# Second attention's keys spread by ScalarE instead of Pool, one semaphore for spent score tiles, and a later output product, in an eight-layer cross-attention kernel

## The chip, the cores and the metric

The kernel runs on one core of a Trainium2 chip. Its time is the device time of one execution in microseconds; lower is better. The core has five engines with instruction queues of their own: TensorE (PE, with its weight loads shown apart as PEld), VectorE (DVE), ScalarE (ACT), Pool (GpSimd) and SyncE (SP), which issues the loads and stores. Each engine works through its queue in order and waits on semaphores that other engines raise.

## The reference, cut to what matters

Eight layers run one after the other on x (32 sequences of 64 positions, 128 features) with a context of the same shape: four times cross-attention and a feed-forward layer, each added to x. The change touches the layers named 1 (an output product only), 2 and 3:

```
x = x + L1_xattn(layernorm(x), ctx)     # one head, 128 features
x = x + L1_ffn(layernorm(x))            # 8 experts, top 2, two iterations
x = x + L2_xattn(layernorm(x), ctx)     # 16 heads of 8 features, full softmax
x = x + L2_ffn(layernorm(x))
x = x + L3_xattn(layernorm(x), ctx)     # 16 heads of 8, a window term and a top-64 cut
x = x + L3_ffn(layernorm(x))

# attention with 16 heads (both late ones)
q = (x @ Wq.T + bq) / sqrt(8);  k = ctx @ Wk.T + bk;  v = ctx @ Wv.T + bv
out = softmax(q k^T [+ mask]) v @ Wo.T + bo
```

## The kernel before, in words

x stays in the core's memory as 16 tiles of 128 rows (two sequences of 64). The work of the engines is written as lists, one for each engine, of (kind, tile) pairs; a list is played in order, and each kind issues a few instructions with their waits. A first section runs layer 0 and most of layer 1's attention tile by tile (the "front" jobs). A second section runs the expert layer in four chunks of 512 rows and two iterations, with the attention's late tiles 12 to 15 put in between (LATE_TILES, `with_late`). The second attention (n = 2 in `attention`, the page's name for layer 2's) begins inside the last turns of the expert layer (PE_END, ACT_END, DVE_END, POOL_END) and goes on in the lists ATT_PE, ATT_ACT, ATT_DVE and ATT_POOL: step by step, each kind works on the tile that lies its lag behind the step. The third attention (n = 3) uses the same functions, in lists that also hold the second half of layer 2's feed-forward and the last layer (LATE_PE, LATE_ACT, LATE_DVE, LATE_POOL).

One tile of these attentions goes through: "lnt0" (layernormed rows transposed, L639, kept by ScalarE, L649), "qk" on TensorE (in n = 2 keys L2042, then queries L2044, one bank of the accumulator memory), "qk" on ScalarE (keys with their bias to kT2, L2089; queries scaled to qT2, L2090, which frees the bank), "km" on Pool (L2157: the keys copied four times, each copy multiplied by a column that is one on the features of one of four heads and zero elsewhere, so that one matmul gives the scores of four heads), "s" on TensorE (mask L1974, then scores L1984, into banks 0 to 3), "max" on VectorE (L2109), "s" on VectorE (L2119: scores less maximum), "s" on ScalarE (exponentials, L2096), "t" (transposes, L2014; kept by ScalarE, L2082), "av" (L2033), division on VectorE (L2128, L2141), "ot" and "out" (L2006, L2020), "add" and "stats" on VectorE, "tail" and "bias" on Pool (L517, L520, L620) and "tail" on VectorE (L526). The third attention forms its keys ahead, by ScalarE, with `keep_keys` (L1929), so it has no "km".

The order of the steps: in the second attention TensorE plays s, lnt, v, ot, t, out, av, qk, lnt0 in each step, and ScalarE lnt, v, ot, t, qk, lnt0, s. With the lags, "t" of a step takes the tile whose exponentials ScalarE took at the end of the step before.

The eight banks have two counters each, `full` and `free`. `fill` makes TensorE wait until the bank's last reader has raised `free`; `filled` waits for TensorE; `stored` waits until the bank has been read. In the score banks it is VectorE's L2119 that frees bank 0; VectorE then waits for that write itself and raises `free` of banks 1 to 3 one by one (L2124).

In the expert layer, banks of the small jobs are given in rotation, by the place of a job in TensorE's order:

```
for i, x in enumerate(pe_order + a2_pe):
    ...
        k = END_BANKS.get((job, n), ATT_BANKS.get(job)) if i >= turning else len(small_jobs) % BANKS
```

`with_late` puts jobs of a late front tile behind named jobs of a turn: "pt", "att" (attended values, L883, to which VectorE adds bias and input, L1085) and "ou" (the output product, L900, added to x by VectorE in "add2"). For a turn of the first iteration TensorE's order is: H0, H1, pt, mask products A0, B0, att, H2, A1, H3, B1, A2, B2, AB, then "ou", H s (the shared expert's hidden product), F of the chunk before (three banks: L1584 and two of L1588), the beta products (L1557, L1561). VectorE's "add2" comes behind mask A2, before B2 and AB.

Of the kernel before, what the change touches and what calls it, by code (L numbers as in the profile page):

```python
# [23 lines left out]
ALU = mybir.AluOpType  # L24
# [124 lines left out]
def build(nc, A, out, stop=99):  # L149
    banks = Banks()  # L150
    ctx = ExitStack()
    with ctx:
# [102 lines left out]
        def ps(k, n=512, m=0):  # L255
            return psum[:, k, m:m + n]
# [1025 lines left out]
        def of_prev(kind):  # L1282
# [11 lines left out]
                   ("max", 1), ("s", 1), ("own", 5), of_prev("Z"), of_last("G"), ("apply", 5), of_last("Z")]  # L1294
        POOL_END = [("root", 0), ("root", 1), ("own", 0), ("own", 1), ("root", 2), ("root", 3), ("own", 2), ("own", 3), ("root", 4), ("own", 4), ("km", 0), ("km", 1),
                    ("km", 2), ("root", 5), ("own", 5), ("km", 3)]
        END_BANKS = {("ha1A", PREV): 7, ("ha1B", PREV): 5, ("f21", PREV): 4, ("hh1", LAST): 5, ("f110", LAST): 6, ("f111", LAST): 7,
# [4 lines left out]
        ATT_DVE = [("own", 0), ("max", 4), ("tail", 8), ("add", 7), ("s", 4), ("rsum", 6), ("stats", 7), ("av", 6), ("apply", 0)]  # L1302
        ATT_POOL = [("root", 0), ("km", 2), ("tail", 7), ("bias", 8), ("own", 1)]
        ATT_LAST = 9
# [86 lines left out]
        def with_late(order, new, engine):  # L1391

            n = LATE_TILES.get(new)
            if n is None:
                return order
            old = n - 1
            of_old = next((x[1:3] for x in order if x[0] == "F"), (0, 0))
            at = {"pe": [(("H", 1), "pt", old), (("H", 2) if new[1] else ("M", "B0"), "att", old), (("F", *of_old, None) if new[1] else ("M", "AB"), "ou", old), (("B", BETA), "l2", old),
                         (("X", BETA), "qk", n), (("G", *of_old, None) if new[1] == 0 else ("B", GATE), "as", n)],
                  "act": [(("H", 1), "pt", old), (("F", *of_old, None), "l2", old), (("C", BETA), "qk", n)],  # L1400
                  "dve": [(("M", "B0" if new[1] else "A0"), "att", old), (("M", "A2"), "add2", old), (("M", "AB"), "apply2", old), (("clamp", None), "as", n),
                          (("U", None), "p", n)]}[engine]
            if new == (2, 0):
                moves = {"pe": [(("R", 3, 0, None), ("X", *new, BETA)), (("L", 3, 0, None), ("ha", *of_old, None))], "act": [(("R", 3, 0, None), ("C", *new, BETA))], "dve": []}[engine]
                for x, after in moves:
                    order.remove(x)
                    order.insert(order.index(after) + 1, x)
            order = put(order, new, [x for x in at if x[2] < TILES])
            if engine == "act" and n < TILES:
                order = [("D", *new, n) if x == ("D", *new, None) else x for x in order]  # L1410
            return order
# [465 lines left out]
        def sp_load_later(sp):  # L1877
# [22 lines left out]
            sclA[:, :, :].rearrange("p h d -> p (h d)"), prjB[:, :, :].rearrange("p h d -> p (h d)"), ctx_tok[:, :], w1f[:, 0:B * S])]  # L1900
        bk3 = sb("bk3", [P, QUAD])
        v3_built = sem("v3_built")
        ahead = {}
# [39 lines left out]
        def attention(n, before, bias, own=None):  # L1943
# [15 lines left out]
            max2 = carve(2 * H2).rearrange("p (u h) -> p u h", u=2)  # L1959
            kT2 = carve(2 * P).rearrange("p (u k) -> p u k", u=2) if late else None  # L1960
            assert used["n"] <= (24 * C1 if late else ARENA - (2 * 2 * HALF * 18 + HALF + QUAD)), used
            spread, maxed, exped, inverted = (sem(f"a{n}_{x}") for x in ("spread", "max", "exp", "rsum"))

            def on_pe(pe, kind, n_tile):
# [4 lines left out]
                if kind == "s":  # L1969
                    u = t.n % 2  # L1970
                    for i in (0, 2, 1, 3):
                        r = slice(i // 2 * S, (i // 2 + 1) * S)
                        fill(pe, a, f"s{i}", t)
                        nc.tensor.matmul(ps(a.bank(f"s{i}", t), QUAD * S), twiceb[r, :], m23b[r, n - 2, 0:QUAD * S], start=True, stop=False)  # L1974
                    stored(pe, a, "qk", t)
                    if n == 3:
                        kept(pe, "K", t)
                    else:
                        pe.wait_ge(spread, t.times(1, 1))
                    keys = km3[t.n // TC][:, t.n % TC, :, :, :] if n == 3 else km[:, u, :, :, :]  # L1980
# [67 lines left out]
            def on_act(act, kind, n_tile):  # L2048
# [34 lines left out]
                if kind == "qk":  # L2083
                    u, k = t.n % 2, a.bank("qk", t)
                    filled(act, a, "qk", t)
                    if t.n >= 2:
                        filled(act, a, "s3", t - 2)
                    if n == 2:
                        nc.scalar.activation(kT2[:, u, :], ps(k, P, P), ACT.Identity, bias=vec("a2_bk"))  # L2089
                    nc.scalar.activation(qT2[:, u, :], ps(k, P), ACT.Identity, bias=bqs[:, n - 1:n], scale=DH2 ** -0.5).then_inc(free[k], 1)  # L2090
                if kind == "lnt0":
                    before.store(act, t)
                if kind == "s":
                    for i in range(4):
                        stored(act, a, f"s{i}", t)
                    nc.scalar.activation(e2[:, t.n % 2, :, :], e2[:, t.n % 2, :, :], ACT.Exp).then_inc(exped, 1)  # L2096

            def on_dve(dve, kind, n_tile):
# [15 lines left out]
                if kind == "s":  # L2114
                    u = t.n % 2
                    if t.n >= 2:
# [3 lines left out]
                                            max2[:, u, :].rearrange("p (a h) -> p a h", h=QUAD).unsqueeze(3).to_broadcast((P, 4, QUAD, S)), ALU.subtract) \  # L2120
                        .then_inc(free[0], 1)
                    stored(dve, a, "s0", t)
                    for i in range(1, 4):
                        dve.sem_inc(free[i], 1)  # L2124
                if kind == "rsum":
# [20 lines left out]
            def on_pool(pool, kind, n_tile):  # L2146
                t = At(n_tile)
                if kind == "root":
                    before.root(pool, t)
                if kind == "km":  # L2150
                    u = t.n % 2
                    stored(pool, a, "qk", t)
                    if t.n == 0:
                        pool.wait_ge(a_half, 2 * (n - 1))
                    if t.n >= 2:
                        filled(pool, a, "s3", t - 2)
                    pool.tensor_tensor(km[:, u, :, :, :], kT2[:, u, :].rearrange("p (b k) -> p b k", b=2).unsqueeze(2).to_broadcast((P, 2, QUAD, S)),  # L2157
                                       head4.unsqueeze(1).unsqueeze(3).to_broadcast((P, 2, QUAD, S)), ALU.mult).then_inc(spread, 1)
                if kind == "tail":
# [11 lines left out]
            def dve_build(dve):  # L2171
# [5 lines left out]
                dve.wait_ge(a_half, 2)  # L2177
                nc.vector.tensor_scalar(bk3[:, :], head4, vec("a3_bk"), None, ALU.mult).then_inc(a_half, 1)
                nc.vector.tensor_copy(Vx.rearrange("p u g (r c) -> p (u g) r c", c=9)[:, :, :, DH2],
                                      mat(const, CONST, "half").unsqueeze(1).to_broadcast((P, 4 * HALF, 2))).then_inc(a_built, 2)  # L2180
# [634 lines left out]
```

## Time and profile before

| | |
|---|---|
| median of three runs | 864.5 us (860.74 to 865.0) |
| the profiled execution | 864.41 us, span 862.3 us |
| TensorE busy, granted clock | 94%, 0.995 of full speed |
| VectorE, ScalarE, Pool busy | 73%, 66%, 33% |
| second attention | about 610 to 700 us of the span |
| third attention | about 738 to 830 us |

The span is what the profiler saw from the first to the last instruction; the execution's own time is 2.1 us longer. TensorE's busy time is modelled, with pipelined matmuls overlapping, so a full row does not mean that no wait is left. Pool's times are rough.

### The profile page before, as it was taken

What the parts mean: (1) busy time and instruction counts of PE and PEld (TensorE: products, weight loads), DVE (VectorE), ACT (ScalarE), POOL (GpSimd) and SP (SyncE); (2) the same over time, 40 slices, a digit from 0 to 9 for tenths busy, and PEclk for the clock granted to TensorE, in tenths of its full rate; (3) what the DMA queues carried; (4) which work ended last, traced back from release to release, by engine and by line L of the source; (5) the groups of instructions that cost most, each with busy time, mean ns of one, the idle gap of its engine ahead of it and who ended that gap; (6) DMA issues with size and microseconds to landing.
All of it is one profiled execution on the core that took longest, in us unless ns stands there. A gap on an engine that the chain in (4) does not pass through costs nothing.

```text
span 862.3 us, 20490 instructions
## 1 busy us (share of the span) xinstructions
PE 814.8 (94%) x7364; PEld 569.8 (66%) x7364; DVE 630.6 (73%) x1587; ACT 566.0 (66%) x1597; POOL 287.1 (33%) x587
## 2 busy tenths in 40 slices
PE   8999999999999999999999899999899989899986
PEld 8887888888889986644444444444466755676652
DVE  5677777677776665676785847765989867889876
ACT  3666667767777766786546466456467779777664
POOL 4355445444454443210000000002156620334455
PEclk9999999999999999999999999999999999999999
DMA  8700000000000000000000000000000000000000
GB/s 335 162 2 2 1 2 2 2 2 1 2 1 2 2 1 2 1 1 0 1 1 0 1 1 0 1 0 1 1 28 3 4 3 1 3 3 3 3 15 37
DMA packets 7887, 13.54 MB, mean 16 GB/s; under 512 B 4342, under 2 KB 5100, under 8 KB 7532
## 3 DMA queue, kind: packets, MB, share of 16 engines
q1 hardware_dynamic: 7788, 12.24, 4.5%
q8 instruction: 60, 0.98, 0.5%
q14 instruction: 39, 0.32, 0.1%
HBM read 11.19 MB, written 1.05 MB: 14 GB/s over the span
## 4 chain that ended last, share of the span: by engine, by line
PE 60%; DVE 17%; POOL 10%; issue 6%; ACT 6%; DMA 1%; DVEq 0%; POOLq 0%; SPq 0%; ACTq 0%
PE psum L1561 10%; PE psum L772 6%; POOL rstd L520 4%; PE psum L812 4%; PE psum L755 3%; DVE arena L2119 3%; PE psum L1547 3%; PE psum L764 3%; POOL arena L1100 2%; PE psum L1570 2%; DVE negmax L1010 2%; PE psum L840 2%; PE psum L2014 2%; PE psum L790 2%; ACT arena L910 2%
## 5 line engine op out<-in xcount | busy, mean ns | idle before, releaser
L517 POOL TENSOR_TENSOR ve<-mv,epsv 128x1 f32<-128x1 f32 x176 | 36.3, 206 | 459.0 <-DVE mv L512 459.0
L1561 PE MATMUL psum<-arena,w1f 128*128 128x512 f32 x240 | 109.5, 592 | 0.0
L520 POOL TENSOR_TENSOR rstd<-ve,epsv 128x1 f32<-128x1 f32 x176 | 101.4, 576 | 13.8
L910 ACT ACTIVATE arena<-psum,negmax 128x128 f32<-128x128 f32 x256 | 90.6, 408 | 22.1 <-DVE negmax L1010 22.1
L1561 PEld LDWEIGHTS psum<-arena,w1f 128*128 128x128 f32 x240 | 45.5, 190 | 48.9 <-issue 45.0
L1100 POOL TENSOR_TENSOR arena<-arena,rsum 128x512 f32<-128x512 f32 x64 | 65.2, 1039 | 5.6 <-DVE rsum L1016 5.6
L910 ACT ACTIVATION_READ_ACCUMULATOR arena<-psum,negmax 128x1 f32 x256 | 63.4, 248 | 0.0
L1010 DVE TENSOR_REDUCE negmax<-psum 128x8 f32<-128x1024 f32 x32 | 39.2, 1225 | 32.9 <-PE psum L812 32.9
L755 PE MATMUL psum<-arena,sclA 128*128 128x128 f32 x512 | 62.5, 275 | 0.1
L772 PE MATMUL psum<-arena 128*128 128x512 f32 x128 | 61.3, 598 | 0.7 <-DVE arena L1005 0.4
L840 PE MATMUL psum<-prjB,arena 128*128 128x128 f32 x512 | 59.9, 275 | 0.0
L755 PEld LDWEIGHTS psum<-arena,sclA 128*128 128x128 f32 x512 | 59.7, 192 | 0.3 <-ACT arena L964 0.3
L812 PE MATMUL psum<-arena 128*128 128x128 f32 x512 | 59.9, 275 | 0.0
L812 PEld LDWEIGHTS psum<-arena 128*128 128x128 f32 x512 | 58.7, 192 | 1.6 <-issue 1.4
L840 PEld LDWEIGHTS psum<-prjB,arena 128*128 128x128 f32 x512 | 58.5, 192 | 0.2 <-issue 0.2
L526 DVE TENSOR_SCALAR yln<-x_tok,mv,rstd 128x128 f32<-128x128 f32 x128 | 51.6, 415 | 8.9 <-POOL rstd L520 8.3
L649 ACT ACTIVATE lnT<-psum 128x128 f32<-128x128 f32 x96 | 26.1, 276 | 39.3 <-PE psum L639 38.4
L507 DVE BATCH_NORM_STATS2 st<-x_tok 128x6 f32<-128x128 f32 x128 | 36.5, 285 | 18.1 <-DVE arena L2119 5.0
L999 DVE COPY arena<-psum 128x512 f32<-128x512 f32 x64 | 42.6, 678 | 7.9 <-PE psum L755 7.8
L576 DVE TENSOR_TENSOR x_tok<-x_tok,psum 128x128 f32<-128x128 f32 x80 | 22.7, 283 | 30.8 <-PE psum L900 14.6
L2109 DVE TENSOR_REDUCE arena<-psum 128x16 f32<-128x1024 f32 x32 | 39.1, 1223 | 2.8 <-PE psum L1984 2.4
L2096 ACT ACTIVATE arena<-arena 128x1024 f32<-128x1024 f32 x32 | 33.9, 1059 | 9.0 <-DVEq L2124 8.9
(376 smaller groups left out, 1980.1 us busy)
## 6 DMA issues: line engine op xcount, KB each, us to landing
w<-in_w0qk SPq DMA_DIRECT2D x2, 512.0 KB, 5.0
w<-in_w0vo SPq DMA_DIRECT2D x1, 1024.0 KB, 7.6
cT<-in_cT SPq DMA_DIRECT2D x1, 1024.0 KB, 15.8
out<-x_tok SPq DMA_DIRECT2D x4, 256.0 KB, 2.2
rows<-in_rows SPq DMA_DIRECT2D x1, 836.0 KB, 13.1
x_tok<-in_x_tok SPq DMA_DIRECT2D x1, 768.0 KB, 9.8
ctx_tok<-in_ctx_tok SPq DMA_DIRECT2D x1, 768.0 KB, 11.0
wa<-in_wa SPq DMA_DIRECT2D x1, 768.0 KB, 17.1
```

Source lines behind the costliest of these rows:

```text
L520: pool.tensor_tensor(rstd[:, u, self.i:self.i + 1], ve[:, u, self.i:self.i + 1], epsv[:, 1:2], ALU.pow) \
L526: nc.vector.tensor_scalar(yln[:, u, self.i, :], src, mv[:, u, self.i, 0:1], rstd[:, u, self.i:self.i + 1], ALU.subtract, ALU.mult).then_in ...
L755: m = nc.tensor.matmul(ps(k, P, j * P), sclA[:, 4 * c + j, :], kvT[:, t.n % 2, :, S:P], start=True, stop=True)
L772: nc.tensor.matmul(ps(a0.bank(job, t)), kvk[:, t.n % 2, b, :], pT0[:, b, 4 * half:4 * half + 4, :], start=True, stop=True).then_inc(full[a ...
L812: m = nc.tensor.matmul(ps(a0.bank(job, t), P, j * P), q0T[:, u, b, h:h + 2, :].rearrange("p h q -> p (h q)"), kvT[:, u, b, :], start=True, ...
L840: m = nc.tensor.matmul(ps(a0.bank("out", t), D), u0T[:, u, h, :], prjB[:, h, :], start=h == 0, stop=h == H0 - 1)
L910: m = nc.scalar.activation(e0[:, b, g, :], ps(k, P, j * P), ACT.Exp, bias=negmax0[:, b, g:g + 1], accum_out=sum0[:, b, g:g + 1])
L999: nc.vector.tensor_copy(q0T[:, t.n % 2, :, 4 * c:4 * c + 4, :], ps(k).rearrange("p (h b q) -> p b h q", h=4, b=2)) \
L1010: nc.vector.tensor_reduce(negmax0[:, b, :], psum[:, 2 * b:2 * b + 2, :].rearrange("p a (g k) -> p (a g) k", g=4), AX.X, ALU.max, negate=Tr ...
L1100: pool.tensor_tensor(p0[:, b, g, :], e0[:, b, g, :], rsum0[:, b, g].unsqueeze(2).to_broadcast((P, 4, P)), ALU.mult).then_inc(a0_probs, 1)
L1561: nc.tensor.matmul(ps(k), w1("e2", j * 384 + arg * D, j * 384 + (arg + 1) * D), f1_Hm[:, n, 2 * j + i, :], start=False, stop=False)
L2109: nc.vector.tensor_reduce(max2[:, u, :], s, AX.X, ALU.max).then_inc(maxed, 1)
```

## The change

Four edits. First, in the second attention ScalarE writes the spread keys itself: four activations per tile out of the bank, each with a scale column (head4, one of four) and a bias column (the key bias times that column, bk2, formed once by VectorE); kT2, "km" and the semaphore `spread` are gone. Second, L2119 raises one new semaphore `spent`; TensorE waits on it before the next tile's scores (the banks' counters are used for tile 0 only), ScalarE waits on it before the exponentials, and VectorE raises the four banks' counters once, by 16, after the last tile. This holds for both late attentions. Third, "ou" of the late tiles is put behind F in every turn (before: in turns of the first iteration, front tiles 12 and 15, behind AB). Fourth, Pool's lists lose "km".

```diff
-            at = {"pe": [..., (("F", *of_old, None) if new[1] else ("M", "AB"), "ou", old), ...
+            at = {"pe": [..., (("F", *of_old, None), "ou", old), ...
...
-        ATT_POOL = [("root", 0), ("km", 2), ("tail", 7), ("bias", 8), ("own", 1)]
+        ATT_POOL = [("root", 0), ("tail", 7), ("bias", 8), ("own", 1)]
...
+        bk2 = sb("bk2", [P, QUAD])
...
                     for i in (0, 2, 1, 3):
                         r = slice(i // 2 * S, (i // 2 + 1) * S)
-                        fill(pe, a, f"s{i}", t)
+                        if t.n == 0:
+                            fill(pe, a, f"s{i}", t)
+                        else:
+                            pe.wait_ge(spent, t.n)
...
                     if n == 3:
                         kept(pe, "K", t)
-                    else:
-                        pe.wait_ge(spread, t.times(1, 1))
...
                     if n == 2:
-                        nc.scalar.activation(kT2[:, u, :], ps(k, P, P), ACT.Identity, bias=vec("a2_bk"))
+                        if t.n == 0:
+                            act.wait_ge(a_half, 4)
+                        for h in range(QUAD):
+                            nc.scalar.activation(km[:, u, :, h, :], ps(k, P, P).rearrange("p (b k) -> p b k", b=2), ACT.Identity,
+                                                 bias=bk2[:, h:h + 1], scale=head4[:, h:h + 1])
                     nc.scalar.activation(qT2[:, u, :], ps(k, P), ACT.Identity, bias=bqs[:, n - 1:n], scale=DH2 ** -0.5).then_inc(free[k], 1)
...
                 if kind == "s":
-                    for i in range(4):
-                        stored(act, a, f"s{i}", t)
+                    act.wait_ge(spent, t.times(1, 1))
...
-                        .then_inc(free[0], 1)
-                    stored(dve, a, "s0", t)
-                    for i in range(1, 4):
-                        dve.sem_inc(free[i], 1)
+                        .then_inc(spent, 1)
+                    if t.n == TILES - 1:
+                        dve.wait_ge(spent, TILES)
+                        for i in range(4):
+                            dve.sem_inc(free[i], TILES)
...
-                if kind == "km":
-                    u = t.n % 2
-                    stored(pool, a, "qk", t)
...
-                    pool.tensor_tensor(km[:, u, :, :, :], kT2[:, u, :]..., head4..., ALU.mult).then_inc(spread, 1)
...
+                nc.vector.tensor_scalar(bk2[:, :], head4, vec("a2_bk"), None, ALU.mult).then_inc(a_half, 1)
```

## Rows read from the trace of the kernel before

**Rows 1.** The page, part 1: busy us (share of the span) and instructions of each engine.
```profile
PE 814.8 (94%) x7364; PEld 569.8 (66%) x7364; DVE 630.6 (73%) x1587; ACT 566.0 (66%) x1597; POOL 287.1 (33%) x587
```

**Rows 2.** Busy time by stage: window and its length, busy us (instructions) by engine, clock, DMA.
```profile
655.00:660.00 5.00, 4.90 (x112) 3.60 (x110) 4.60 (x12) 3.77 (x12) 3.33 (x9) 1.00 0.01 3
...
760.00:780.00 20.00, 18.00 (x416) 13.67 (x403) 17.46 (x64) 14.29 (x33) 6.50 (x15) 1.00 0.01 3
```

**Rows 3.** Timeline, TensorE, second attention: start, us, instruction, count [idle before, releaser].
```profile
656.62 0.39 PE L2044 MATMUL psum<-lnT,wa 128*128 128x128 f32 x2
...
659.23 1.04 PE L2014 MATMUL psum<-const,arena 128*128 128x128 f32 x8
...
661.57 0.39 PE L2044 MATMUL psum<-lnT,wa 128*128 128x128 f32 x2
...
662.17 0.54 PE L1974 MATMUL psum<-m23b,twiceb 64*128 64x256 bf16 x4
```

**Rows 4.** The same timeline, VectorE.
```profile
658.25 0.62 DVE L526 TENSOR_SCALAR yln<-x_tok,mv,rstd 128x128 f32<-128x128 f32 x1
...
660.42 0.34 DVE L526 TENSOR_SCALAR yln<-x_tok,mv,rstd 128x128 f32<-128x128 f32 x1
...
660.89 1.22 DVE L2119 TENSOR_TENSOR arena<-psum,arena 128x1024 f32<-128x1024 f32 x1
```

**Rows 5.** The same timeline, ScalarE.
```profile
657.04 0.37 ACT L2089 ACTIVATE arena<-psum,vecs 128x128 f32<-128x128 f32 x1 [0.97 <-PE psum L2044]
657.31 0.36 ACT L2090 ACTIVATE arena<-psum,bqs 128x128 f32<-128x128 f32 x1
657.56 0.28 ACT L649 ACTIVATE lnT<-psum 128x128 f32<-128x128 f32 x1
657.71 1.07 ACT L2096 ACTIVATE arena<-arena 128x1024 f32<-128x1024 f32 x1
```

**Rows 6.** Timeline, TensorE, entry of the second attention, and tile 13's transposes.
```profile
614.87 0.69 PE L1984 MATMUL psum<-arena 32*64 32x256 f32 x16 [0.33 <-ACT arena L2090]
...
625.12 0.63 PE L2014 MATMUL psum<-const,arena 128*128 128x128 f32 x4 [0.29 <-ACT lnT L649]
...
630.09 1.09 PE L2014 MATMUL psum<-const,arena 128*128 128x128 f32 x8
...
688.61 1.04 PE L2014 MATMUL psum<-const,arena 128*128 128x128 f32 x8
```

**Rows 7.** Timeline, ScalarE, entry of the second attention.
```profile
612.82 0.37 ACT L2089 ACTIVATE arena<-psum,vecs 128x128 f32<-128x128 f32 x1 [1.53 <-PE psum L2044]
...
624.70 0.27 ACT L649 ACTIVATE lnT<-psum 128x128 f32<-128x128 f32 x1
...
627.96 1.07 ACT L2096 ACTIVATE arena<-arena 128x1024 f32<-128x1024 f32 x1
```

**Rows 8.** Timeline, Pool, second attention.
```profile
657.74 1.04 POOL L2157 TENSOR_TENSOR arena<-arena 128x512 f32<-128x512 f32 x1 [1.51 <-ACT arena L2090]
```

**Rows 9.** Timeline, ScalarE, layer 0: activations with a scale and a bias column.
```profile
102.97 0.45 ACT L962 ACTIVATE arena<-psum,vecs 128x128 f32<-128x128 f32 x1
103.31 0.46 ACT L964 ACTIVATE arena<-psum,vecs 128x128 f32<-128x128 f32 x1
```

**Rows 10.** Waits, 738 to 830 us: engine and line, what for: us, times, longest.
```profile
DVE st L507 <- DVE arena L2119: 4.6, 14, 0.3
```

**Rows 11.** The chain that ended last: first and last of nine.
```profile
749.47 1.23 DVE arena L2119
...
826.75 1.14 DVE arena L2119
```

**Rows 12.** Timeline, TensorE, expert layer: the output product of tiles 12 and 15.
```profile
382.82 0.46 PE L900 MATMUL psum<-wa,ctx_tok 128*128 128x128 f32 x2 [1.48 <-DVE ctx_tok L1085]
...
488.64 0.46 PE L900 MATMUL psum<-wa,ctx_tok 128*128 128x128 f32 x2 [1.85 <-DVE ctx_tok L1085]
```

**Rows 13.** Waits, 380 to 612 us.
```profile
DVE f_lb L1757 <- ACT arena L1648: 24.1, 6, 9.6
```

More of the change, by code:

```diff
@@ L1294, in build @@
                    ("max", 1), ("s", 1), ("own", 5), of_prev("Z"), of_last("G"), ("apply", 5), of_last("Z")]
-        POOL_END = [("root", 0), ("root", 1), ("own", 0), ("own", 1), ("root", 2), ("root", 3), ("own", 2), ("own", 3), ("root", 4), ("own", 4), ("km", 0), ("km", 1),
-                    ("km", 2), ("root", 5), ("own", 5), ("km", 3)]
+        POOL_END = [("root", 0), ("root", 1), ("own", 0), ("own", 1), ("root", 2), ("root", 3), ("own", 2), ("own", 3), ("root", 4), ("own", 4), ("root", 5), ("own", 5)]
         END_BANKS = {("ha1A", PREV): 7, ("ha1B", PREV): 5, ("f21", PREV): 4, ("hh1", LAST): 5, ("f110", LAST): 6, ("f111", LAST): 7,
@@ L1397, in with_late @@
             of_old = next((x[1:3] for x in order if x[0] == "F"), (0, 0))
-            at = {"pe": [(("H", 1), "pt", old), (("H", 2) if new[1] else ("M", "B0"), "att", old), (("F", *of_old, None) if new[1] else ("M", "AB"), "ou", old), (("B", BETA), "l2", old),
+            at = {"pe": [(("H", 1), "pt", old), (("H", 2) if new[1] else ("M", "B0"), "att", old), (("F", *of_old, None), "ou", old), (("B", BETA), "l2", old),
                          (("X", BETA), "qk", n), (("G", *of_old, None) if new[1] == 0 else ("B", GATE), "as", n)],
@@ L1959, in attention @@
             max2 = carve(2 * H2).rearrange("p (u h) -> p u h", u=2)
-            kT2 = carve(2 * P).rearrange("p (u k) -> p u k", u=2) if late else None
             assert used["n"] <= (24 * C1 if late else ARENA - (2 * 2 * HALF * 18 + HALF + QUAD)), used
-            spread, maxed, exped, inverted = (sem(f"a{n}_{x}") for x in ("spread", "max", "exp", "rsum"))
+            maxed, exped, inverted, spent = (sem(f"a{n}_{x}") for x in ("max", "exp", "rsum", "spent"))
             def on_pe(pe, kind, n_tile):
@@ L2149, in on_pool @@
                     before.root(pool, t)
-                if kind == "km":
-                    u = t.n % 2
-                    stored(pool, a, "qk", t)
[L2153 to L2158, printed above, removed]
                 if kind == "tail":
```

## The prediction

> **What bounds the kernel now.** I read the page first: TensorE is busy for 94% of the span [rows 1], so time is won or lost where TensorE waits or where a loop through the other engines is longer than its own work. The change touches three stretches: the second attention (about 610 to 700 us), two places of the expert layer before it, and the third attention (about 738 to 830 us). So I took a table by stage next. In a stretch of the second attention TensorE is busy 4.90 of 5.00 us, VectorE 4.60, ScalarE 3.77 and Pool 3.33 [rows 2]. ScalarE seems to have more than a microsecond to spare, but that average doesn't say when.
>
> The timelines do. One tile of the second attention takes some 4.95 us (queries at 656.62 and 661.57) [rows 3]. VectorE's subtraction (L2119), the last to read the scores, starts at 660.89 and lasts 1.22, and TensorE fills the score banks anew at 662.17 [rows 3, 4]. This loop (scores, transposes, output product, VectorE's add, VectorE's subtraction, scores again) sets the step now.
>
> There is a second loop. TensorE ends the queries (L2044) at 656.62 + 0.39 = 657.01; ScalarE starts on them at 657.04, after 0.97 idle, then stores one transposed tile and then takes the exponentials, in that order [rows 5]; the next transposes (L2014) on TensorE need those exponentials; and behind the transposes TensorE has the output product, the attended values and the next keys and queries. Its length: keys 0.27 + queries 0.25 + store 0.15 + exponentials 1.07 = 1.74 on ScalarE [rows 5], a hand-over to TensorE, from the transposes at 659.23 to the end of the queries 661.57 + 0.39 - 659.23 = 2.73 [rows 3], and 0.03 back. For the hand-over one row bears: transposes that waited for a ScalarE store, ended at 624.70 + 0.27 = 624.97, started at 625.12, 0.15 later [rows 6, 7]; between 0 and this I take 0.10. Sum 4.60. So this loop has only 0.35 to spare of the 4.95: the exponentials end at 657.71 + 1.07 = 658.78 and the transposes start at 659.23. ScalarE's 0.97 idle is a wait for queries inside this loop, not free time.
>
> **Keys spread by ScalarE.** Removed: Pool's multiplication, 16 of 1.04 us [rows 8], and one ScalarE activation of 128x128 with a bias column per tile, 0.27 from start to start [rows 5]. Added: four activations of 128x128 per tile, each with a bias column and a scale column. The trace has this very form at L962: 128x128 out of PSUM, both columns, same grouped output, 0.45 long and 0.34 from its start to the next instruction's [rows 9]. Four make 1.36, so ScalarE has 1.09 us more per tile, all of it between the queries' arrival and the exponentials. The second loop becomes 4.60 + 1.09 = 5.69 us, longer than 4.95. The bounds: 0.15 apiece (a store without columns, [rows 5]) gives 4.60 + 0.33 = 4.93, nothing lost; 0.45 apiece, no overlap at all, gives 6.13.
>
> "ScalarE: Activation LUTs" of the Trainium skill, section "What ACT_TABLE_LOAD costs", gives 186 ns + 0.833 ns per element, some 93 ns more per column operand, and 93 ns of overlap between neighbours: 386 ns from start to start here, an estimate by that page, where the row has 0.34. By the page the loop would be 5.87 and the total some 2 us higher; the row decides.
>
> How many steps: the transposes of tile 1 start at 630.09 and of tile 13 at 688.61 [rows 6], 58.5 us for twelve steps; tile 13's are the last behind key pieces, since the keys run two steps ahead of the scores. Twelve of 5.69 make 68.3, the first about 0.3 shorter (no output product yet). So +9.5.
>
> Before them comes the entry. The keys of tile 0 start at 612.82 [rows 7]; tile 1's keys and queries on TensorE need the same bank, so they come 1.09 later. The scores of tile 0, queued behind them, stood idle 0.33 before 614.87 [rows 6]; by the code the last thing that they waited for was Pool's multiplication, which is gone. So 1.09 - 0.33 = 0.76 stay. Tile 2's pieces delay the first transposes, which have slack only in their second half; I carry 0.9 to tile 3. Its pieces add 1.09 before the exponentials of tile 1, which now end at 627.96 + 1.07 = 629.03, with TensorE on at 630.09 [rows 6, 7]: 0.96 to spare after the hand-over. Left: 0.9 + 1.09 - 0.96 = 1.0. Second attention in all +10.5, between 0 (pieces at 0.15, the entry's loss against the freed VectorE) and +16 (pieces at 0.45).
>
> What Pool gives back: VectorE's normalisation beside the multiplication takes 0.62, against 0.34 elsewhere [rows 4, 8]. That frees 0.28 us of VectorE per tile, but VectorE is not in the loop that now decides, so I count nothing. It would count if the first loop still decided (a rival below).
>
> **One semaphore of spent tiles.** Before, VectorE waits after each subtraction for its own write and then issues three increments; ScalarE and TensorE wait for single banks. All that goes except in the last tile, where one wait and four increments stand. The trace shows the price as VectorE idle behind L2119: 0.33 each, 4.6 us in 14 waits between 738 and 830 us [rows 10]. In the second attention it is covered by the longer loop. In the third it is not: the chain of waits runs from subtraction through this gap, the statistics, Pool's roots, the normalisation and the add to the next subtraction. Of the 16 subtractions there, nine are on the chain with the gap behind them, the first at 749.47 and the last at 826.75 [rows 11]; elsewhere TensorE leads. 9 x 0.33 = 3.0 us won. Bounds: 0 (Pool's roots or TensorE take the place) to 16 x 0.33 = 5.3. The next thing late there is TensorE: busy 18.00 of 20.00 us [rows 2], it allows some 0.5 of a step of 5.1, so the gap fits and little more.
>
> **Late attended values.** Moved on TensorE: the output product (L900, two matmuls, no DMA) of front tiles 12 and 15, past the shared hidden product H s and the three products of F. TensorE waited for VectorE's attended values before them 1.48 and 1.85 us [rows 12], so 3.3 could be won. I count nothing, for the code's banks: jobs take banks in rotation of eight in TensorE's order, and between the attended values ("att") and the moved product stand exactly H2, A1, H3, B1, A2, B2, AB, seven jobs. The moved product had the bank of "att"; after the move H s has it. Filling it waits until VectorE has read the attended values, the event that the product waited for. So TensorE stops at the same place, and does F first and the product after. Queued behind it on VectorE: add2, then masks B2 and AB; they come 1 to 4 us later, but TensorE reaches their users only in the second half of the beta products, and VectorE waits later in each of these turns for ScalarE's beta anyway (24.1 us in six waits [rows 13]). Bounds -3.3 and +1.
>
> One more VectorE instruction of 128x4 builds the bias columns, once; nothing.
>
> **Sum.** The profiled execution took 864.41 us, with 862.3 of span; the median of the three runs is 864.5, the same. 864.4 + 10.5 - 3.0 + 0 = **871.9 us**, 0.9% slower.
>
> **Rivals.**
> Faster: ScalarE's idle time swallows the pieces. Place: the 0.97 before L2089. It decides if four pieces cost under 0.27 + 0.35 = 0.62, that is 0.15 apiece; the store's 0.15 speaks for it, the 0.34 of the same form against. Then the first loop decides, VectorE is lighter by 0.28 + 0.33 a tile, and TensorE, busy 4.90 of 5.00, allows 0.1 of this: 12 x 0.1 = 1.2, and with 3.0 to 5.3 from the third attention about 859. "GPSIMD Engine Reference" of the Trainium skill, section "Key points", says that Pool shares its SBUF interfaces with VectorE, which speaks for this side; by that rule, with 0.62 against 0.34, the trace agrees.
>
> The move does what it says: if H s doesn't meet the bank, TensorE wins the 3.3: 868.6, about no change.
>
> The third attention gives nothing: VectorE's next wait, for Pool's roots, ends as late as now. 874.9. Against it: the roots wait for statistics behind the very gap.
>
> **How the numbers follow.** Forecast 0.60, third attention without gain 0.15, the move pays 0.12, swallowed 0.13. Half a per cent, 4.3 us, is about what a measurement of this kernel tells from no change: slower means above 868.8. Of the forecast's own spread (867 to 875) 0.05 lie below that, with the 0.12: 0.17 for the same, 0.70 slower, 0.13 faster. The range leaves out the swallowed case and a little above: 865 to 876.5.
>
> **What would show it.** Right: tiles of the second attention 5.6 to 5.8 us apart, TensorE idle before L2014 until ScalarE's exponentials, ScalarE idle before the first key piece still near 0.9, tile 13's transposes some 10 us later; in the third attention no idle behind the subtraction; TensorE stopped before H s until VectorE's attended values. Wrong: pieces started 0.2 apart or closer, steps still at 4.9, or H s started before the attended values were read.

## The result, and the profile after

The changed kernel takes 872.0 us (median of 4 runs, 869.9 to 880.23); the kernel before took 864.75 us beside it (median of 4). The ratio is 1.0107, with a 95% interval of 1.0071 to 1.0143. Run once more beside the last experiments, it took 872.07 us against 863.53, ratio 1.0099 [1.0073, 1.0124]. So the change makes the kernel about 1% slower; 871.9 was forecast. The profiled execution shown here took 869.9 us, with a span of 867.9.

The page, part 1 [rows 1 before]: TensorE and VectorE are a little less busy, ScalarE 15.9 us more (48 more instructions, 16 tiles by three), Pool 16.0 less (16 instructions).

```profile
PE 811.5 (94%) x7364; PEld 564.6 (65%) x7364; DVE 625.4 (72%) x1588; ACT 581.9 (67%) x1645; POOL 271.1 (31%) x571
```

**Second attention.** The timeline of TensorE (start, us, instruction, count, idle before and its releaser), one tile and the start of the next, to lay beside [rows 3]:

```profile
657.26 1.09 PE L2014 MATMUL psum<-const,arena 128*128 128x128 f32 x8 [0.78 <-ACT arena L2099]
658.26 0.46 PE L2020 MATMUL psum<-wa,arena 128*128 128x128 f32 x2
658.65 0.74 PE L2033 MATMUL psum<-arena 128*32 128x18 f32 x64
659.32 0.49 PE L2042 MATMUL psum<-cT,wa 128*128 128x128 f32 x2
659.64 0.39 PE L2044 MATMUL psum<-lnT,wa 128*128 128x128 f32 x2
...
663.00 1.09 PE L2014 MATMUL psum<-const,arena 128*128 128x128 f32 x8 [0.78 <-ACT arena L2099]
```

From transposes to transposes it is 663.00 - 657.26 = 5.74 us (before, 58.5 us for twelve steps, 4.88 on the mean). TensorE now stands idle 0.78 before the transposes, and what releases it is ScalarE's exponentials (now L2099). The timeline of ScalarE, the same tile, answers to [rows 5]:

```profile
660.07 1.51 ACT L2092 ACTIVATE arena<-psum,bk,arena 128x128 f32<-128x128 f32 x4 [0.97 <-PE psum L2044]
661.46 0.38 ACT L2094 ACTIVATE arena<-psum,bqs 128x128 f32<-128x128 f32 x1
661.71 0.30 ACT L649 ACTIVATE lnT<-psum 128x128 f32<-128x128 f32 x1
661.86 1.08 ACT L2099 ACTIVATE arena<-arena 128x1024 f32<-128x1024 f32 x1
```

ScalarE's 0.97 of idle ahead of the keys is still there, to the hundredth. It was never free: it is the part of the loop in which ScalarE waits for TensorE's queries. Behind it the keys take 661.46 - 660.07 = 1.39 instead of 0.27. The waits of TensorE, 625 to 697 us (total, times, longest), say the same in one row: eleven waits; before, TensorE had none for the exponentials.

```profile
PE psum L2014 <- ACT arena L2099: 8.6, 11, 0.8
```

The timeline of VectorE, the same stretch, against [rows 4]: of the two normalisations (L526) of a step, the first, which took 0.62 beside Pool's multiplication, takes 0.34 like the second; behind the second VectorE waits 1.45 for TensorE's output product. It is lighter, and not in the loop.

```profile
660.82 0.34 DVE L526 TENSOR_SCALAR yln<-x_tok,mv,rstd 128x128 f32<-128x128 f32 x1
...
662.71 0.34 DVE L526 TENSOR_SCALAR yln<-x_tok,mv,rstd 128x128 f32<-128x128 f32 x1
664.49 0.29 DVE L576 TENSOR_TENSOR x_tok<-x_tok,psum 128x128 f32<-128x128 f32 x1 [1.45 <-PE psum L2020]
```

The transposes of tile 1 start at 629.24 and of tile 13 at 697.25: 68.0 us for the twelve steps, where [rows 6] had 58.5. The same timeline of TensorE, with tile 0's first scores ahead of them:

```profile
612.25 0.90 PE L1984 MATMUL psum<-arena 32*64 32x256 f32 x16
...
629.24 1.09 PE L2014 MATMUL psum<-const,arena 128*128 128x128 f32 x8
...
697.25 1.09 PE L2014 MATMUL psum<-const,arena 128*128 128x128 f32 x8 [0.45 <-ACT arena L2099]
```

**Third attention.** The waits of VectorE, 738 to 840 us, against [rows 10]: the 4.6 us behind the subtraction (now L2122) shrank to 0.4; the last tile keeps its wait. In its place VectorE waits for TensorE's scores (L2112 for L1984), 3.9 us in ten waits; before, that was 0.9 in three.

```profile
DVE arena L2112 <- PE psum L1984: 3.9, 10, 0.7
...
DVE st L507 <- DVE arena L2122: 0.4, 1, 0.4
```

The sixteen tiles' transposes, from the first to the last, span 84.22 us (751.42 to 835.64), where it was 87.17. The chain of waits tells what limits now. One step of it (start, us, what):

```profile
764.65 0.43 PE psum L2044 x2
765.11 0.37 ACT arena L2094
765.48 0.17 ACT arena L2076
765.65 0.59 ACT arena L2082
766.25 0.47 issue
766.72 0.30 ACT arena L2071
767.03 0.32 ACT arena L2071
767.38 0.72 ACT arena L2447
768.10 0.17 ACT lnT L649
768.32 0.33 PE psum L639
...
769.59 0.43 PE psum L2044 x2
```

From the queries (L2044) through seven pieces of ScalarE's work and an issue (time in which the engine waited for nothing that the profile shows) back to the queries: 769.59 - 764.65 = 4.94. VectorE, whose subtractions were the chain in [rows 11], doesn't appear in this step; in the whole stage three of its subtractions are left on the chain (at 748.88, 784.24 and 831.32).

**The move.** Timeline of TensorE, expert layer, tile 12 (the first two rows) and tile 15, against [rows 12]. L268 are products of constants that the kernel puts ahead of H s (`keep_clock`):

```profile
381.27 0.65 PE L1544 MATMUL psum<-lnT,w1f 128*64 128x256 f32 x4 [1.38 <-DVE ctx_tok L1085]
...
384.03 0.38 PE L900 MATMUL psum<-wa,ctx_tok 128*128 128x128 f32 x2
...
486.85 1.83 PE L268 MATMUL psum<-const 128*128 128x128 f32 x14 [1.76 <-DVE ctx_tok L1085]
```

The output product (L900) itself waits for nothing any more, but the work now ahead of it does, for the same event: VectorE's attended values (L1085). 1.48 became 1.38, and 1.85 became 1.76.

### The profile page after: what moved, and what is told of

Its sections match the earlier page's. It is cut to its first block, busy times and chain, and to the rows that moved or that the text cites. A ratio compares the mean times of both kernels' runs of the same rounds, so it can differ in the third digit from the quotient of the medians.

```text
span 867.9 us, 20341 instructions
## 1 busy us (share of the span) xinstructions
PE 811.5 (94%) x7364; PEld 564.6 (65%) x7364; DVE 625.4 (72%) x1588; ACT 581.9 (67%) x1645; POOL 271.1 (31%) x571
## 4 chain that ended last, share of the span: by engine, by line
PE 61%; DVE 13%; ACT 12%; POOL 8%; issue 5%; DMA 1%; DVEq 0%; POOLq 0%; SPq 0%; ACTq 0%
PE psum L1560 10%; PE psum L772 6%; PE psum L812 4%; POOL rstd L520 3%; PE psum L755 3%; PE psum L2014 3%; PE psum L1546 3%; PE psum L764 3%; ACT arena L2092 3%; POOL arena L1100 2%; PE psum L1569 2%; DVE negmax L1010 2%; PE psum L840 2%; ACT arena L910 2%; PE psum L2522 2%
## 5 line engine op out<-in xcount | busy, mean ns | idle before, releaser
L840 PEld LDWEIGHTS psum<-prjB,arena 128*128 128x128 f32 x512 | 58.5, 192 | 0.2 <-issue 0.2
L526 DVE TENSOR_SCALAR yln<-x_tok,mv,rstd 128x128 f32<-128x128 f32 x128 | 49.1, 395 | 7.6 <-POOL rstd L520 7.3
L2112 DVE TENSOR_REDUCE arena<-psum 128x16 f32<-128x1024 f32 x32 | 39.2, 1225 | 10.8 <-PE psum L1984 10.4
L2014 PE MATMUL psum<-const,arena 128*128 128x128 f32 x256 | 35.8, 279 | 10.8 <-ACT arena L2099 9.1
```

What stands on the lines that cost most here:

```text
L526: nc.vector.tensor_scalar(yln[:, u, self.i, :], src, mv[:, u, self.i, 0:1], rstd[:, u, self.i:self.i + 1], ALU.subtract, ALU.mult).then_in ...
L840: m = nc.tensor.matmul(ps(a0.bank("out", t), D), u0T[:, u, h, :], prjB[:, h, :], start=h == 0, stop=h == H0 - 1)
L2014: m = nc.tensor.transpose(ps(k, P, j * P), e2[:, t.n % 2, h:h + 2, :].rearrange("p h k -> p (h k)"), ident)
```

## The experiments

The theory: the loop TensorE queries, ScalarE pieces, exponentials, transposes makes the loss; the semaphore wins some 3 us in the third attention; the bank of the attended values turns the move into nothing. The main rival: the pieces hide in ScalarE's idle time and something else makes the loss. First each part was put into the kernel before, alone. Steps are counted from the transposes (L2014) of one tile to those of the next.

**The semaphore alone.** Pool still spreads the keys. So that the number of semaphores stays, the one that tells that Pool's zeroing is done is merged with its neighbour.

```
...
-                        .then_inc(free[0], 1)
-                    stored(dve, a, "s0", t)
-                    for i in range(1, 4):
-                        dve.sem_inc(free[i], 1)
+                        .then_inc(spent, 1)
+                    if t.n == TILES - 1:
+                        dve.wait_ge(spent, TILES)
+                        for i in range(4):
+                            dve.sem_inc(free[i], TILES)
...
```

> The kernel before with one edit of the three: the one semaphore of spent tiles (Pool still spreads the keys, the output product stands where it stood). My theory: in the third attention nine gaps of 0.33 us behind the subtraction leave the chain, -3.0; in the second the first loop still decides and TensorE gets the four score banks at once, 0.1 a tile, -1.2: about 860.5 us, step of the second attention 4.8. Rival A, the gain of the changed kernel's third attention came from Pool being idle or from the shift of the stages, not from this semaphore: 864.7, gaps gone, steps of the third attention still 5.1. Rival B, all sixteen gaps count in both attentions: 854 to 855.

Measured: 858.93 us, ratio 0.9936 [0.9912, 0.9961]: some 5.5 us faster (0.0064 of 863.91; the interval, 3.4 to 7.6, holds the 4.2 that the stages show). The third attention spans 83.95 (-3.2), and the twelve steps of the second 57.5 (-1.0). There the semaphore is worth something as long as VectorE's loop decides; in the changed kernel the longer loop covers it. The waits of VectorE here, 736 to 826 us:

```profile
DVE arena L2111 <- PE psum L1987: 4.0, 10, 0.8
...
DVE st L507 <- DVE arena L2121: 0.4, 1, 0.4
```

They are those of the changed kernel. So what the third attention wins comes from the semaphore alone.

**The keys alone**, with the old semaphores and the product in its old place. The edit is shown against the changed kernel:

```
...
-            maxed, exped, inverted, spent = (sem(f"a{n}_{x}") for x in ("max", "exp", "rsum", "spent"))
+            maxed, exped, inverted = (sem(f"a{n}_{x}") for x in ("max", "exp", "rsum"))
...
-                    act.wait_ge(spent, t.times(1, 1))
+                    for i in range(4):
+                        stored(act, a, f"s{i}", t)
...
```

> The kernel before with one edit: ScalarE spreads the keys, banks of scores freed one by one as before. My theory: loop through queries, four pieces and exponentials 5.7 us a tile, +9.5, and +1.0 at the entry: 875.2 us, TensorE idle 0.8 before each tile's transposes. Rival: ScalarE's pieces are cheap and the loss of the changed kernel comes from the new semaphore or from the moved product: 862 to 865.

Measured: 876.01 us, ratio 1.0136 [1.0112, 1.0159]. The steps are 5.73 and 5.74, the twelve make 68.0, as in the changed kernel. Timeline of TensorE, two tiles:

```profile
658.86 1.09 PE L2011 MATMUL psum<-const,arena 128*128 128x128 f32 x8 [0.71 <-ACT arena L2097]
...
664.59 1.09 PE L2011 MATMUL psum<-const,arena 128*128 128x128 f32 x8 [0.71 <-ACT arena L2097]
```

The whole loss is here, +11.7 us (0.0136 of 863.9), and the rest of the change gives some 3 of it back (the changed kernel has 1.0107 and 1.0099 against 1.0136).

**The move alone:**

```
-            at = {"pe": [..., (("F", *of_old, None) if new[1] else ("M", "AB"), "ou", old), ...
+            at = {"pe": [..., (("F", *of_old, None), "ou", old), ...
```

> The kernel before with one edit: the output product of front tiles 12 and 15 behind the first layer's products F. My theory: the shared hidden product takes the bank of the attended values and stops TensorE at the same place: -0.3 at most, 864.4 us, TensorE idle about 1.4 and 1.8 before L1545 or the clock-keeping matmuls before it. Rival: the moved product pays what it waited, 3.3: 861.4, no such idle.

Measured: 862.36 us, ratio 0.9984 [0.9965, 1.0004]: no change that can be told. Timeline of TensorE at the two places:

```profile
381.21 0.65 PE L1545 MATMUL psum<-lnT,w1f 128*64 128x256 f32 x4 [1.38 <-DVE ctx_tok L1085]
...
486.78 1.83 PE L268 MATMUL psum<-const 128*128 128x128 f32 x14 [1.76 <-DVE ctx_tok L1085]
```

**The move, with the banks as they were.** The same edit, but each job of the expert layer keeps the PSUM bank that it had before the move:

```
+        rotation, turned_banks = list(pe_order), {}
+        for n, c in ((12, 1), (15, 2)):
+            rotation.remove(front("ou", n))
+            rotation.insert(rotation.index(("M", c, 0, "AB")) + 1, front("ou", n))
+        for x in rotation[:turning]:
+            names = FRONT_OUT.get(x[1], (x[1],)) if x[0] == "front" else outputs(x) if len(x) == 4 else att_outputs(x[0])
+            for job in names:
+                turned_banks[x[0] == "front", job, x[2] if x[0] == "front" else x[1]] = len(turned_banks) % BANKS
...
-                small_jobs.append((fills, job, n, len(small_jobs) % BANKS if k is None else k))
+                small_jobs.append((fills, job, n, turned_banks[x[0] == "front", job, n] if i < turning else len(small_jobs) % BANKS if k is None else k))
```

> The same move, but every job keeps the bank that it had before the move, so the shared hidden product doesn't meet the bank of the attended values. If the bank is the cause: TensorE goes from the last mask product straight to the shared hidden product, both waits gone, -3.0: 861.7 us. If VectorE's x after the first iteration, which F needs, ends as late as the attended values (rival), TensorE stops before L1584 instead and the time stays 864.5.

Measured: 858.4 us, ratio 0.9945 [0.9925, 0.9965]. At both places the wait is gone, and no other has come for it:

```profile
379.76 0.65 PE L1553 MATMUL psum<-lnT,w1f 128*64 128x256 f32 x4
...
483.50 1.73 PE L268 MATMUL psum<-const 128*128 128x128 f32 x14
```

Between the move alone and this, only banks differ, and 0.0039 of 864 = 3.4 us lie between the ratios. In the two profiles, with the clock full up to there, tile 1's transposes in the second attention start at 626.66 and 623.27, 3.4 apart too. So the bank is what kept the move from paying, shown directly. Against the kernel before the gain is 0.0055 of 863.9 = 4.8 us, above the 3.3 of the two waits; the interval (3.0 to 6.5 us) holds 3.3.

**Semaphore and move with kept banks**, Pool spreading the keys (the two edits above together):

> The kernel before with the new semaphore and with the later output product whose neighbours keep their banks; Pool spreads the keys. The two edits lie in different stages, so my theory has them add: 0.9936 x 0.9945 = 0.988, 853.6 us against 863.9; second attention 4.8 us a tile. Rival: the stages interact (the earlier start or VectorE's freed time is lost to the next wait) and only the larger of the two stays: 858.

Measured: 854.48 us, ratio 0.9891 [0.9864, 0.9918], the best so far: faster than both kernels. The gains add: 0.0064 + 0.0055 = 0.0119 alone, 0.0109 together.

**What a piece costs.** The changed kernel with the four pieces done twice, the second time into memory that nothing reads:

```
...
+                        for h in range(QUAD):
+                            nc.scalar.activation(extra[:, u, h, :, :], ps(k, P, P).rearrange("p (b k) -> p b k", b=2), ACT.Identity,
+                                                 bias=bk2[:, h:h + 1], scale=head4[:, h:h + 1])
```

> The changed kernel with eight pieces a tile: the four of the keys, and four more of the same form into an unused stretch (the result is the reference's). If the loop queries, pieces, exponentials, transposes sets the step, each piece counts in full: 5.74 + 4 x 0.34 = 7.1 us a tile, +16.5 in the second attention and +1.4 at the entry, about 889 us. Rival, ScalarE's own work or a wait elsewhere sets the step (ScalarE has some 0.9 us idle a tile in the trace of the changed kernel): 6.6 a tile, 883.

Measured: 904.64 us, ratio 1.0484 [1.0451, 1.0516]: the step was right and the time was not. Timeline of TensorE and table by stage (window, busy by engine, granted clock):

```profile
682.97 1.09 PE L2015 MATMUL psum<-const,arena 128*128 128x128 f32 x8 [0.78 <-ACT arena L2103]
...
690.09 1.09 PE L2015 MATMUL psum<-const,arena 128*128 128x128 f32 x8 [0.78 <-ACT arena L2103]
```

```profile
640.00:680.00 40.00, 30.69 (x536) 22.44 (x536) 19.50 (x53) 29.27 (x78) 9.25 (x25) 0.74 0.01 2
680.00:690.00 10.00, 5.63 (x119) 3.76 (x118) 5.84 (x14) 8.99 (x26) 3.99 (x11) 1.00 0.01 2
```

Where the clock is full, the step is 690.09 - 682.97 = 7.12, as expected: four more pieces, 1.38 us more. In most of the stage, though, the granted clock is 0.74 on the mean, that is, part of the time at 1.2 GHz instead of 2.4, the transposes there take up to 1.97 instead of 1.09, and steps of up to 8.9 come out. The twelve steps make 94.1 us, 8.7 more than 12 x 7.12. At the entry the clock falls too: from tile 0's keys to tile 1's transposes it is 634.37 - 609.32 = 25.05, some 5 us more than forecast. So most of the miss lies in stretches at the lower clock. That the longer idle time of TensorE brings them fits, but no run shows it by itself.

**Pieces without columns.** Plain copies in place of the activations with a scale and a bias column:

```
-                            nc.scalar.activation(km[:, u, :, h, :], ps(k, P, P).rearrange("p (b k) -> p b k", b=2), ACT.Identity,
-                                                 bias=bk2[:, h:h + 1], scale=head4[:, h:h + 1])
+                            nc.scalar.activation(km[:, u, :, h, :], ps(k, P, P).rearrange("p (b k) -> p b k", b=2), ACT.Copy)
```

> The changed kernel with pieces that are plain copies, without scale and bias columns (leaves the masking of heads and the key bias out). If the columns make the price, pieces come 0.17 apart instead of 0.34: loop 4.60 - 0.27 + 0.68 = 5.0 us a tile, -0.7 x 12 = -8.5: about 862. Rival, the four writes into spread keys or the two-part output make it: pieces still 0.3 apart and 869.

Measured: 861.23 us, ratio 0.9966 [0.9946, 0.9985]; steps 4.99 and 5.00. Timeline of ScalarE:

```profile
659.62 0.79 ACT L2092 ACTIVATE arena<-psum 128x128 f32<-128x128 f32 x4 [0.97 <-PE psum L2044]
660.26 0.39 ACT L2093 ACTIVATE arena<-psum,bqs 128x128 f32<-128x128 f32 x1
```

and of TensorE, two tiles:

```profile
661.82 1.09 PE L2014 MATMUL psum<-const,arena 128*128 128x128 f32 x8
...
666.82 1.09 PE L2014 MATMUL psum<-const,arena 128*128 128x128 f32 x8
```

Four plain pieces take 0.64 from start to the next instruction's start (0.16 each), four with columns 1.39 (0.35 each). The difference, 0.75, is the difference of the steps (5.74 - 5.00 = 0.74). So every 0.1 us of ScalarE between queries and exponentials is 0.1 us of the step, and the columns decide about the sign of the change as a whole. Yet even plain pieces are not quite swallowed: ScalarE's loop still sets the step, and the twelve make 59.3 us where the semaphore alone has 57.5.

**The next limit of the third attention.** If ScalarE's loop there holds the step at 4.93, storing the tile (f2 store) ahead of the rounding (f2 round) should shorten it. Built on the semaphore and the move with kept banks:

```
-        LATE_ACT = [..., ("f3 p", 0), ("f2 round", 0), ("f2 store", 3), ("s", 5), ...
+        LATE_ACT = [..., ("f3 p", 0), ("f2 store", 3), ("f2 round", 0), ("s", 5), ...
```

> As the kernel with both good edits, and in the third attention ScalarE stores the feed-forward's transposed tile before it rounds the next hidden piece. In the changed kernel's trace a loop queries, ScalarE's seven activations, that store, TensorE's next transposes and scores sets 4.93 us a tile there. If it does, 0.6 leaves it and the plain steps go to about 4.7, TensorE's own work: -1 to -1.5 us. Rival: VectorE's chain is at 4.9 too, no change.

Measured: 854.15 us, ratio 0.9892 [0.9867, 0.9917], the same time as without the edit, where 1 to 1.5 us less was forecast. The plain steps fall from 4.93 to 4.63, but the step behind them, the first that also plays the last layer's gate ("f3 gate"), grows from 6.38 to 6.94, and the stage as a whole takes 83.85 instead of 84.02. The loop was the limit of the plain steps; most of what they win is given back at the gate.

**Pool busy again.** The changed kernel, with Pool still doing one multiplication of 128x512 per tile, of constants, into memory that nothing reads:

```
...
+                if kind == "km":
...
+                    pool.tensor_tensor(extra[:, u, :, :, :], ident.rearrange("p (b k) -> p b k", b=2).unsqueeze(2).to_broadcast((P, 2, QUAD, S)),
+                                       head4.unsqueeze(1).unsqueeze(3).to_broadcast((P, 2, QUAD, S)), ALU.mult).then_inc(spread, 1)
...
```

> The changed kernel, but Pool still does one multiplication of 128x512 per tile in the second attention, of constants into memory that nothing reads. Theory: the loop TensorE queries - ScalarE pieces - exponentials - transposes (5.74 a tile) decides and VectorE has room in it, so VectorE's normalisation (L526) goes back from 0.34 to about 0.62 and nothing else changes: steps 5.74, time as that of the changed kernel (872, ratio to before 1.010 to 1.011). Rival: VectorE counts in the step, and Pool's freed memory interface already pays 0.28 a tile: then 12 x 0.28 = 3.4 us more, 875.4.

Measured: 872.4 us, ratio 1.0101 [1.008, 1.0122], that of the changed kernel. Steps 5.72 to 5.74. The first normalisation of a step stays at 0.34 and doesn't go back to the 0.62 expected, because the multiplication now starts later in the step and no longer lies beside it. The second takes 0.40 and waits for Pool's roots, which are queued behind the multiplication. Timeline of VectorE (the first two rows are the second normalisation and the add behind it):

```profile
661.85 0.40 DVE L526 TENSOR_SCALAR yln<-x_tok,mv,rstd 128x128 f32<-128x128 f32 x1 [1.03 <-POOL rstd L520]
662.50 0.29 DVE L576 TENSOR_TENSOR x_tok<-x_tok,psum 128x128 f32<-128x128 f32 x1 [0.25 <-PE psum L2022]
...
664.56 0.34 DVE L526 TENSOR_SCALAR yln<-x_tok,mv,rstd 128x128 f32<-128x128 f32 x1
```

The wait for Pool comes out of VectorE's wait for the output product, which falls from 1.45 to 0.25, and the step stays. So VectorE has over 1 us of room in the step, far more than the 0.28, and Pool's and VectorE's freed time is worth nothing while the longer loop decides. How far Pool slows VectorE by itself this run doesn't tell.

**The changed kernel with the banks kept**, and the changed kernel again:

> The changed kernel, whole, but with every job of the expert layer in the PSUM bank that it had before the move. Theory (the bank of the attended values turned the move into nothing, and the parts add): 872 less the 5.5 that this bought when the move was alone = 866.5; no wait before H s, TensorE goes from the masks straight to it. Rival: what the move wins is taken back at the entry of the second attention, which now begins with ScalarE's pieces: 870 to 872.

> The changed kernel once more, unaltered, beside the two others of this call, for a ratio on the same chip: 872 (1.010 to 1.011 of before).

Measured: 868.99 us, ratio 1.0045 [1.0025, 1.0065], against 872.07, ratio 1.0099 [1.0073, 1.0124]. By the ratios the bank costs the changed kernel 4.7 us (0.0054 of 863.5), by the medians 3.1; the forecast was 5.5. The rival (the entry of the second attention takes it back) would have left 870 to 872. By the ratio it falls, if not by much (the interval ends at 869.1); the trace is plainer: both waits are gone, and tile 1's transposes start at 625.72, 3.5 us ahead of the changed kernel's 629.24, with the clock falling at the entry in both.

## Why the prediction was right

**The loop of the second attention** held. Predicted: steps of 5.69 and +9.5 for the twelve; shown: 5.74, and 68.0 - 58.5 = +9.5. The difference of 0.05 is made of small ones: the pieces 1.39 (1.36 had been taken from [rows 9]), TensorE's part 2.77 (for 2.73), the hand-over 0.06 (for 0.10), the rest 0.02. The first three steps are shorter than the rest (5.36, 5.60 and 5.59), and the last is (5.57), 0.84 us together, where 0.3 had been allowed for the first alone. This makes up for twelve times 0.05: the mechanism and the step are right, but that the sum comes out to the tenth is luck. The keys alone and the pieces without columns show the cause, not only the time: nothing but ScalarE's time between queries and exponentials was changed between steps of 5.74 and of 5.00.

The price of a piece was the dispute. The page "ScalarE: Activation LUTs" of the Trainium skill, section "What ACT_TABLE_LOAD costs", led to 0.386 from start to start; the row of the same form to 0.34; measured 0.345 to 0.35. What that page says of a column operand holds here: two of them cost 0.35 - 0.16 = 0.19 (the pieces without columns, with Copy for Identity), as twice its 93 ns do. What was too high is the rest: without columns its figures give 0.20 (186 + 0.833 x 128 - 93 ns, an estimate by that page), measured 0.16.

**The entry** held: from tile 0's keys on ScalarE to the first scores on TensorE, 614.87 - 612.82 = 2.05 before and 612.25 - 609.47 = 2.78 after: +0.73, predicted 0.76. To the transposes of tile 1 a stretch without a fallen clock is needed; in the kernel with Pool busy again, which has one, it is 627.29 - 609.08 = 18.21 against 630.09 - 612.82 = 17.27: +0.94, predicted 1.0. In the changed kernel's own profile, where the clock falls at 612 us, it is 629.24 - 609.47 = 19.77, another 1.56 that the prediction has no term for (last section). The rows of ScalarE's starts:

```profile
609.47 1.51 ACT L2092 ACTIVATE arena<-psum,bk,arena 128x128 f32<-128x128 f32 x4 [1.53 <-PE psum L2044]
```

```profile
609.08 1.50 ACT L2094 ACTIVATE arena<-psum,bk,arena 128x128 f32<-128x128 f32 x4 [1.53 <-PE psum L2046]
```

**The third attention** held in its sum, -2.95 of -3.0, and not in its parts. The prediction took 0.33 off each of nine steps. The plain steps lost only 0.15 (5.08 to 4.93), because the loop of TensorE and ScalarE holds them at 4.93; it was said that TensorE allows some 0.5, and the ScalarE loop, which allows less, was not seen. The first two steps with the gate, and the one ahead of the second, lost more: 7.15 to 6.45, 7.31 to 6.64, 5.55 to 4.93. That the two errors cancel is luck.

**The move** held: nothing, for the bank. All three variants agree (alone, with kept banks, and in the changed kernel with kept banks).

**What the sum left out.** By the two profiles the span grew by 867.9 - 862.3 = 5.6, while the terms give 7.5. Two things in the 1.9 belong to the kernels: the last two steps of the second attention got 0.8 shorter (54.17 against 54.94 from tile 13's transposes to the third attention), which wasn't predicted; and the move won 0.4, half of it in the two waits (0.10 and 0.09). The other 0.7 is what is left of three larger things: two stretches at a lower clock in the execution of the kernel before (3.0 less), one at the entry in that of the changed kernel (1.5 more), and 0.7 more from the last transposes of the third attention to the end (32.26 against 31.58), whose cause stays open. So these two spans agree with the sum less well than they seem to. The medians of several runs differ by 7.3 to 8.5, and it is with them that 7.5 agrees.

## What to carry to other kernels

An engine's idle time inside a loop is no room. Ask who ends the wait: if it is work that this engine itself releases one step later, each microsecond put behind the wait lengthens the loop, after the slack between the two loops (here some 0.3 us, a mean step of 4.88 against a loop of 4.60) is used up. And when a job is moved in an order by which buffers are handed out in rotation, look who inherits its buffer: put into the kernel before, the move was worth 4.8 us with the banks kept, and nothing that can be told without.

## What the runs showed of the hardware

The granted clock falls for short times in twelve of the thirteen profiled executions (not in that of the move alone), at places that differ from run to run. Tables by stage, of the kernel before, then of the changed kernel:

```profile
344.00:350.00 6.00, 5.01 (x35) 4.47 (x34) 3.15 (x11) 3.86 (x12) 2.01 (x6) 0.72 0.00 0
488.00:493.00 5.00, 4.36 (x28) 3.52 (x28) 4.77 (x11) 1.37 (x4) 1.08 (x2) 0.66 0.01 3
```

```profile
611.00:617.00 6.00, 5.71 (x52) 4.04 (x52) 4.42 (x6) 2.93 (x9) 0.00 (x0) 0.72 0.01 3
```

In the changed kernel the first two of these stretches have the full clock. Fourteen matmuls of L268 took 3.04 us in such a stretch of the kernel before and 1.83 in the changed one. Each stretch costs about 1.5 us: behind the first of them the products of L883 start at 378.08, in the changed kernel at 376.63; for the one at the entry it was 1.56. That is half of what this change's smaller parts are worth: two single profiles cannot be subtracted stretch by stretch without looking at the clock. With the pieces doubled the falls became the rule (0.74 over 40 us), where TensorE stood idle for 0.78 and 1.40 us in a step of 7.12.

The stretch at 611 us stands right behind a wait at the entry: TensorE is idle for 1.85 us before tile 1's keys, 0.72 in the kernel before. Of the six profiled executions with pieces that have columns, five show such a stretch there (the changed kernel and its repetition, the keys alone, the pieces doubled, the banks kept); the one with Pool busy again has a wait of 1.85 too and no such stretch, nor has any of the seven others. So it most likely belongs to the change, and costs some 1.5 us where it stands; no run changes the wait alone and shows it.

VectorE's normalisation of 128x128 took up to 0.64 beside Pool's multiplication and 0.34 without it. That agrees with "GPSIMD Engine Reference" of the Trainium skill, section "Key points", by which Pool and VectorE share their interfaces to SBUF; in the kernel with Pool busy again the two don't overlap, and the same normalisation took 0.34.
